# Two buffers for the transposed second norm, and a new table of stage times, in an eight-batch scan and expert block

## The chip, the core and the metric

The kernel runs on one core of a Trainium2 chip. The core's engines have queues of their own and run side by side: TensorE (PE) for matmuls and transposes, VectorE (DVE), ScalarE (ACT), GpSimd (POOL), and SyncE (SP), which issues the DMAs. They meet through semaphores. The time is device microseconds of one launch, the median of three runs.

## What is computed

Eight sequences of 1024 tokens and 256 channels go through a block of two layers. `mod` is a small product of `c` and gives six vectors per sequence.

```python
h = _layernorm(x) * (1 + ca) + sa
x = x + ga * _L0_attn_ref(h, ...)      # a selective scan
h = _layernorm(x) * (1 + cb) + sb      # the second norm
x = x + gb * _L0_ffn_ref(h, ...)       # 2 of 8 experts per token
```

The first layer is a recurrence over the tokens with 16 states per channel, whose decay and input are products of projections of `h`. The second layer takes a softmax over eight logits of each token, keeps the two largest as gates, and sums the gated outputs of the experts.

## The kernel before

The batches b = 0..7 are a pipeline. While DVE scans batch b, the first norm and the projections of b + 1 are made beside it, and the second norm, the routing and the experts of b - 1 follow. A half c is 512 tokens; a batch has 64 scan units u (half, state group q, channel block j and half hf of the channels).

The names of the steps, as the code and the texts below use them:

- Per unit: `exp` (ACT, L724: the decay, six buffers `av`), `mul` and `scan` (DVE, L976 and L989), and per four units `ch` (POOL, L1104: state by C). `y` (PE, L569) sums the states of eight units; `scan` waits for the `y` that frees its buffer.
- First norm: `stat`, `rstd`, `rsb`, `xh`, transposes `xT 0` (PE, L602, read by ACT at L740 into `hT`), the projection `wx` (PE, L611, read by ACT at L748 and L752), its remainder `S` (DVE, L997), `dl` and `sp` (step size), `dt` (POOL).
- Between the layers: `zs`, `z`, `zX` turn the scan's sums back and add them to x; `open` and `seed` prepare the next sums.
- Second norm and routing: `xh 1` (ACT, L866, into four blocks `XM`), `xT 1 b c hf` (PE, L602), whose read-out (ACT, L740) scales, shifts and writes `h2T`; `lg` (PE, L632, logits), read at L784; `lT` (PE, L637); `soft` and `top` (DVE, L1027 to L1047, 17 small instructions, with `softe` of ACT, L890, between); `gT` (PE, L641), read at L791; `gw` writes the gates out, `gl` loads them broadcast.
- Experts: 16 products `xg b c ep` (POOL, L1138: `h2T` times gates, two buffers), 16 steps `f b c ep` (PE, L676, with a bias at L684), `fE` (ACT, L839), `o` (PE, L647), `oX` (DVE, L1011), `out`.

The order on each engine's queue is not found by a scheduler at run time: each step is put at a planned time, which is the batch's start plus an entry of the table `AT` (in units of two scan units), all steps are sorted by it, and each engine runs its own in that order. Entries with the endings P, A and B hold for the second layer of batch 6 and of the two halves of batch 7, those with H and F for batches 0 and 1. So the table moves instructions and never changes their number. Most uses of PSUM between the engines share one bank (`MB`) one after another.

`h2T` has one buffer. The read-out of `xT 1 b c 0` therefore waits, besides for its transposes, until POOL has made the `xg` products of batch b - 1 that read the same half:

```python
if w == 1 and b >= 1 and hf == 0:
    act.wait_ge(s_xg, 16 * (b - 1) + 8 * (c + 1))
```

Of the kernel before, what the change touches and what calls it, by code (L numbers as in the profile page):

```python
# [11 lines left out]
NB, L, D, N, R, E = 8, 1024, 256, 16, 64, 8  # L12
P, BLK, CH = 128, 8, 512
# [5 lines left out]
HS, AS, XG, GL = 8, 6, 2, 2  # L19
# [3 lines left out]

AT = dict(exp=-0.93, mul=0.17, scan=0.35, ch=7.15, Bs=-2.04, y=7.82, stat0=-4.25, stat0s=0.64, rstd0=9.17,
          rsb0=0.36, xh0=13.42, xh0s=0.46, xT0=16.22, xT0h=1.57, xTs=3.3, rxT0=-0.03, wx=3.67, rwx=-0.24, S=-0.5,
          ldx=32.62, gam=43.66, dl0=21.77, dl1=32.96, dls=1.81, rdl=1.02, sp=1.37, dt=8.06, C=24.84, CS=3.7, rC=0.8,
          ddt=35.06, ddts=1.06, ddu=37.17, ddus=1.11, zs=4.19, ldx2=28.06, z=5.05, zX=-0.07, stat1=5.94, stat1s=0.11,
          rstd1=7.25, rsb1=0.65, xh1=9.87, xh1s=0.01, xh1g=3.26, xT1=10.52, xT1h=0.49, xT1s=2.82, rxT1=0.69, lg=14.05,  # L30
          rlg=1.0, lT=0.19, soft=0.37, softe=0.74, top=0.37, gT=1.19, rgT=0.76, gw=8.58, gr=27.83, xg=22.97, xgs=1.77,
          gl=-0.1, f=-3.07, fE=1.57, o=0.87, oX=1.02, out=10.31, md1=-4.98, gates=-3.01, ga=3.62, stat1A=6.6,
          stat1B=6.2, stat1sA=23.15, stat1sB=20.47, rstd1A=7.54, rstd1B=9.74, rsb1A=6.32, rsb1B=3.61, xh1A=13.39,
          xh1B=11.17, xh1sA=1.39, xh1sB=0.49, xh1gA=-7.2, xh1gB=20.35, xT1A=18.55, xT1B=13.48, xT1hA=0.31, xT1hB=0.37,
          xT1sA=39.7, xT1sB=-9.41, rxT1A=-0.39, rxT1B=-0.26, lgA=20.46, lgB=16.34, rlgA=2.04, rlgB=9.4, lTA=3.5,
          lTB=3.6, softA=2.5, softB=0.18, softeA=0.02, softeB=17.34, topA=3.5, topB=2.38, gTA=4.16, gTB=5.26,
          rgTA=2.45, rgTB=15.46, gwA=19.08, gwB=17.37, grA=48.41, grB=41.86, xgA=37.75, xgB=32.54, xgsA=1.16,
          xgsB=1.48, glA=-5.04, glB=-2.58, fA=-2.78, fB=-4.52, fEA=27.48, fEB=26.66, oA=5.19, oB=11.83, oXA=13.27,
          oXB=20.34, outA=19.42, outB=17.26, stat1P=5.08, stat1sP=0.25, rstd1P=6.9, rsb1P=2.55, xh1P=9.63, xh1sP=0.17,
          xh1gP=1.35, xT1P=9.96, xT1hP=0.17, xT1sP=3.42, rxT1P=1.48, lgP=14.25, rlgP=1.03, lTP=0.16, softP=0.61,  # L40
          softeP=0.62, topP=0.7, gTP=0.69, rgTP=1.88, gwP=9.87, grP=27.0, xgP=22.83, xgsP=1.78, glP=-2.97, fP=-2.19,
          fEP=0.88, oP=2.25, oXP=3.68, outP=25.65, rstd0H=-8.44, xh0H=1.09, xh0sH=0.87, xT0H=2.93, xT0hH=0.69,
          xTsH=18.34, rxT0H=-1.29, wxH=8.77, rwxH=-5.53, SH=4.08, dlsH=4.01, rdlH=-1.92, dtH=9.96, CH=30.92, CSH=0.62,
          rCH=-1.55, dl0H=15.33, ldxH=18.25, dduH=7.54, ddusH=1.02, stat0F=8.2, stat0sF=0.16, rstd0F=12.56,
          rsb0F=0.57, xh0F=14.3, xh0sF=0.39, rS=21.76, rSH=-7.38, seed=7.3, x=18.44, mean=15.87, prime=-10.79,
          early=3.6, earlyP=3.27, earlyA=37.77, earlyB=-34.85, halfH=10.01, bn0H=-3.41, rsb0H=6.24, sel=-32.03,
          mdr=-30.77, BsH=-9.2, we=-3.86, openY=0.88, openX=-1.52)

# [215 lines left out]
def adaln_block(nc, x, A_log, WxT, WdtT, b_dt, D_par, Wg, We, be, cT, wmod, out):  # L264
# [3 lines left out]
    with ExitStack() as ctx:  # L268
        def sb(name, shape, dt=F32):
            return ctx.enter_context(nc.sbuf_tensor(name, shape, dt))  # L270
# [274 lines left out]
        def _(pe):  # L545
# [40 lines left out]
            def shared(s):  # L586
# [117 lines left out]
        def _(act):  # L704
# [21 lines left out]
            def read_out(s):  # L726

                if s[0] == "xT":
# [330 lines left out]
        def _(pool):  # L1059
# [46 lines left out]
            for s in plan:  # L1106
# [22 lines left out]
                elif s[0] == "xg":  # L1129
# [43 lines left out]
```

## Time and profile before

| | |
|---|---|
| median of three runs | 1140.89 us (1138.8 to 1141.44) |
| the profiled execution's own span | 1135.8 us |
| DVE busy | 990.9 us, 87% |
| POOL busy | 934.9 us, 82% |
| PE busy | 917.4 us, 81% |
| ACT busy | 781.4 us, 69% |

The span runs from the first to the last instruction of one execution; the time of a run is some 5 us longer. Shares are of the whole span and mix three stages: a head of some 48 us, the scans up to about 1027 us, in which the busy digit of DVE is 9 in nearly each slice, and a tail in which PE makes the remaining expert steps. In a timeline row the columns are the start, the duration, engine, line and operation, and in brackets the idle time of the engine just before, with what ended it. All times are in us.

### The profile page before, as it was taken

To read this page: it belongs to the slowest core of one execution; us is meant where nothing else is said; L and a number is where in the kernel's file an instruction comes from. 1 tells how busy PE (TensorE), PEld (TensorE's weight loads), DVE (VectorE), ACT (ScalarE), POOL (GpSimd) and SP (SyncE) were. 2 spreads that over 40 slices of the span, in tenths; PEclk is the share of its full clock that TensorE was granted. 3 is DMA by queue.
4 is the path that set the end of the run, shared out by engine and by line. 5 is a ranking of instruction groups with operands and counts; after the bars stand their busy time and mean duration, and the time that the engine had idled before them with its cause. 6 is when DMAs were issued, how large, how long until landed. Compare 5 with 4: busy or idle time off the path is not lost. (4 is left out here: it accounts for less than half of the span.)

```text
span 1135.8 us, 14810 instructions
## 1 busy us (share of the span) xinstructions
PE 917.4 (81%) x4187; PEld 581.1 (51%) x4203; DVE 990.9 (87%) x1294; ACT 781.4 (69%) x1618; POOL 934.9 (82%) x373
## 2 busy tenths in 40 slices
PE   6336544699788988899879988899879988699998
PEld 4002111266555655456545656465536655366886
DVE  2799999999999999999999999999999999994200
ACT  5686789588967898588866897688867595442100
POOL 2376667699989999699988999799979998897553
PEclk9556665599999998899899998999889999899999
DMA  4925241627155534546174635556271716411222
GB/s 124 237 62 140 59 111 38 168 84 194 54 136 159 148 103 102 160 108 171 47 169 125 162 83 130 135 138 151 57 188 48 195 47 150 120 34 62 69 85 71
DMA packets 89793, 131.28 MB, mean 116 GB/s; under 512 B 13280, under 2 KB 73256, under 8 KB 89200
## 3 DMA queue, kind: packets, MB, share of 16 engines
q1 hardware_dynamic: 89712, 130.34, 44.8%
q8 instruction: 33, 0.54, 0.2%
q14 instruction: 48, 0.39, 0.1%
HBM read 54.50 MB, written 8.65 MB: 56 GB/s over the span
## 5 line engine op out<-in xcount | busy, mean ns | idle before, releaser
L1104 POOL TENSOR_TENSOR h<-h,Cr 128x2048 f32<-128x2048 f32 (+1 forms) x131 | 582.0, 4444 | 36.4 <-DVE h L989 13.1
L676 PE MATMUL ps<-xg,we 128*128 128x256 f32 x2048 | 492.5, 397 | 6.4 <-POOL xg L1138 3.6
L676 PEld LDWEIGHTS ps<-xg,we 128*128 128x128 f32 x2048 | 399.8, 199 | 88.6 <-issue 28.4
L724 ACT ACTIVATE av<-dd,An 128x512 f32<-128x512 f32 x512 | 351.0, 714 | 70.6 <-DVE h L989 64.4
L1138 POOL TENSOR_TENSOR xg<-h2T,gbc 128x1024 f32<-128x1024 f32 x128 | 303.3, 2372 | 59.0 <-PE ps L676 42.2
L976 DVE TENSOR_TENSOR ps<-ps,dd 128x512 f32<-128x512 f32 x512 | 326.4, 684 | 3.3 <-DMA dd<-src 2.8
L989 DVE TENSOR_TENSOR_SCAN h<-av,kept,ps 128x512 f32<-128x512 f32 x256 | 313.5, 1264 | 3.1 <-PE ps L569 2.5
L989 DVE TENSOR_TENSOR_SCAN h<-av,ps 128x512 f32<-128x512 f32 x256 | 298.0, 1204 | 11.1 <-PE ps L569 8.3
L569 PE MATMUL ps<-h,gam 128*32 128x512 f32 x1024 | 157.1, 741 | 53.6 <-POOL h L1104 25.2
L569 PEld LDWEIGHTS ps<-h,gam 128*32 128x32 f32 x1024 | 31.1, 124 | 134.4 <-issue 99.9
L1011 DVE TENSOR_TENSOR X<-ps,X 128x512 f32<-128x512 f32 x32 | 21.7, 679 | 64.1 <-PE ps L647 64.1
L1102 POOL COPY kept<-h 128x4 f32<-128x4 f32 x64 | 12.6, 197 | 74.0 <-DVE h L989 74.0
L839 ACT ACTIVATE z<-ps,md 128x256 f32<-128x256 f32 x64 | 26.3, 461 | 60.9 <-PE ps L647 30.8
L616 PE MATMUL ps<-rows,wrow 64*128 64x512 f32 x64 | 41.3, 732 | 20.5 <-ACT src L773 11.2
L647 PE MATMUL ps<-identf,z 128*128 128x128 f32 x128 | 23.5, 313 | 36.2 <-ACT z L839 27.3
L623 PE MATMUL ps<-S,sel 64*128 64x512 f32 x64 | 34.6, 546 | 19.7 <-DVE X L1011 6.7
L1120 POOL TENSOR_TENSOR src<-src,hT 128x1024 f32<-128x1024 f32 (+1 forms) x17 | 37.9, 2235 | 13.9 <-ACT src L760 13.9
L740 ACT ACTIVATE h2T<-ps,md 128x512 f32<-128x512 f32 x32 | 24.7, 773 | 32.5 <-PE ps L602 30.5
L623 PEld LDWEIGHTS ps<-S,sel 64*128 64x128 f32 x64 | 12.9, 204 | 64.1 <-issue 33.2
L866 ACT ACTIVATE XM<-X,rs 128x256 f32<-128x256 f32 x64 | 33.4, 589 | 14.7 <-DVE rs L922 14.7
L748 ACT ACTIVATE rows<-ps 64x512 f32<-64x512 f32 x16 | 9.4, 590 | 49.3 <-PE ps L611 49.3
L780 ACT ACTIVATE Cr<-ps 128x512 f32<-128x512 f32 x64 | 37.1, 583 | 8.8 <-PE ps L623 8.5
(105 smaller groups left out, 812.1 us busy)
## 6 DMA issues: line engine op xcount, KB each, us to landing
dd<-src SPq DMA_DIRECT2D x480, 128.0 KB, 2.4
gbc<-gates SPq DMA_DIRECT2D x128, 256.0 KB, 3.4
X<-in_x SPq DMA_DIRECT2D x8, 1024.0 KB, 6.9
out<-X SPq DMA_DIRECT2D x32, 256.0 KB, 3.5
XN<-in_x SPq DMA_DIRECT2D x7, 1024.0 KB, 7.3
dd<-src SPq DMA_DIRECT2D x16, 256.0 KB, 5.0
we<-in_We SPq DMA_DIRECT2D x2, 1024.0 KB, 10.8
XN<-in_x SPq DMA_DIRECT2D x2, 512.0 KB, 4.5
```

Source lines behind the costliest of these rows:

```text
L569: e = pe.matmul(ps[32 * j:32 * j + 32, Y + hf], gam[:, b % 2, 2 * j + hf], state(8 * g + 2 * j + hf), start=False, stop=(q == NQ - 1))
L616: e = pe.matmul(bk, wdt[:, hf * P:(hf + 1) * P], dtr[:, c * CH:(c + 1) * CH], start=True, stop=True)
L623: e = pe.matmul(bk, sel[R:P, NQ + q], S[R:P, b % 2, c * CH:(c + 1) * CH], start=True, stop=True)
L676: e = pe.matmul(bk[:, m * 256:(m + 1) * 256], we[:, hf, 2 * ep + e2, m * P:(m + 1) * P], xg[:, i % XG, e2, hf], start=(ep == e2 == m == hf ...
L724: act.activation(av[:, u % AS], step_of(u, 0), ACT.Exp, scale=An[:, 0, i:i + 1]).then_inc(s_a, 1)
L780: release(act.activation(Cr[:, q], mb(s), ACT.Copy), s)
L866: act.activation(xout, xin, ACT.Identity, bias=rs[:, w, 5, k:k + 1], scale=rs[:, w, 4, k:k + 1]).then_inc(s_xh[w], 1)
L976: dve.tensor_tensor(product(u), spread(u // 8), step_of(u, 1), ALU.mult).then_inc(s_bm, 1)
L989: dve.tensor_tensor_scan(state(u), av[:, u % AS], product(u), kept[:, u % 32:u % 32 + 1] if c else 0.0, ALU.mult, ALU.add).then_inc(s_scan, 1)
L1104: pool.tensor_tensor(hu, hu, Cr[:, q:q + 1].to_broadcast([P, n, CH]), ALU.mult).then_inc(s_ch, n)
L1120: pool.tensor_tensor(parts[1], parts[0], hT[:, b % 2, a:z, c * CH:(c + 1) * CH], ALU.mult).then_inc(s_dtu, 1)
L1138: pool.tensor_tensor(xg[:, i % XG], h2T[:, :, 256 * c:256 * c + 256].unsqueeze(1).to_broadcast([P, 2, 2, 256]), gbc[:, i % GL].unsqueeze(2 ...
```

## The change

`h2T` gets a second buffer. Batch b writes and reads buffer b mod 2, and the read-out waits for the products of batch b - 2 instead of b - 1. Every entry of the table `AT` that differs is a planned time; two lines of it stand for the rest.

```diff
-AT = dict(exp=-0.93, mul=0.17, scan=0.35, ch=7.15, Bs=-2.04, y=7.82, stat0=-4.25, stat0s=0.64, rstd0=9.17,
+AT = dict(exp=-0.83, mul=0.17, scan=0.35, ch=7.01, Bs=-2.46, y=7.71, stat0=-4.25, stat0s=0.64, rstd0=9.17, rsb0=1.01,
...
-        h2T = sb("h2T", [P, 2, L])
+        h2T = sb("h2T", [P, 2, 2, L])
...
-                            e = pe.matmul(bk[32 * j:32 * j + 32, 0:256], wgp[:, hf], h2T[:, hf, 256 * j:256 * j + 256],
+                            e = pe.matmul(bk[32 * j:32 * j + 32, 0:256], wgp[:, hf], h2T[:, b % 2, hf, 256 * j:256 * j + 256],
...
-                    if w == 1 and b >= 1 and hf == 0:
-                        act.wait_ge(s_xg, 16 * (b - 1) + 8 * (c + 1))
+                    if w == 1 and b >= 2 and hf == 0:
+                        act.wait_ge(s_xg, 16 * (b - 2) + 8 * (c + 1))
...
-                    dst = hT[:, b % 2, hf, c * CH:(c + 1) * CH] if w == 0 else h2T[:, hf, c * CH:(c + 1) * CH]
+                    dst = hT[:, b % 2, hf, c * CH:(c + 1) * CH] if w == 0 else h2T[:, b % 2, hf, c * CH:(c + 1) * CH]
...
-                    pool.tensor_tensor(xg[:, i % XG], h2T[:, :, 256 * c:256 * c + 256].unsqueeze(1).to_broadcast([P, 2, 2, 256]),
+                    pool.tensor_tensor(xg[:, i % XG], h2T[:, b % 2, :, 256 * c:256 * c + 256].unsqueeze(1).to_broadcast([P, 2, 2, 256]),
```

POOL's order stays as it was but for one pair (`ch 483` now stands between `xg 6 0 0` and `xg 6 0 1`). On the other engines single steps pass one or two neighbours, in the same places of each batch. Three places follow.

DVE, routing of batch 3, before (L976 `mul`, L989 `scan`, L1027 the first instruction of `soft`):

```order
L989 SCALAR_TENSOR_TENSOR h<-av,ps 128x512 x2
L976 TENSOR_TENSOR ps<-ps,dd 128x512 x2
L989 SCALAR_TENSOR_TENSOR h<-av,ps 128x512 x2
L1027 TENSOR_REDUCE gs<-ps 128x8
L1029 TENSOR_TENSOR pe_t<-ps,gs 128x64
```

And now:

```order
L989 SCALAR_TENSOR_TENSOR h<-av,ps 128x512 x2
L976 TENSOR_TENSOR ps<-ps,dd 128x512 x2
L989 SCALAR_TENSOR_TENSOR h<-av,ps 128x512
L1027 TENSOR_REDUCE gs<-ps 128x8
L1029 TENSOR_TENSOR pe_t<-ps,gs 128x64
```

`soft` and `top` stand one scan earlier; the scan that they passed follows behind the last of them (L1047). In the same way `oX b 2`, `oX b 3` and the second `S` of a batch pass one scan, and `oX b 0` two `mul`.

ACT, the same batch, from the reading of `lg` (L784) to that of `gT` (L791), before (L724 `exp`, L890 `softe`, L866 `xh` of the batch after next, L839 `fE 2 3`):

```order
L784 ACTIVATE gam<-ps 128x256
L724 ACTIVATE av<-dd,An 128x512
L890 ACTIVATE pe_t<-pe_t 128x64
L866 ACTIVATE XN<-XN,rs 128x256
L724 ACTIVATE av<-dd,An 128x512
L866 ACTIVATE XN<-XN,rs 128x256
L791 ACTIVATE G<-ps 64x128
L839 ACTIVATE z<-ps,md 128x256 x2
```

And now:

```order
L784 ACTIVATE gam<-ps 128x256
L724 ACTIVATE av<-dd,An 128x512
L866 ACTIVATE XN<-XN,rs 128x256
L890 ACTIVATE pe_t<-pe_t 128x64
L724 ACTIVATE av<-dd,An 128x512
L839 ACTIVATE z<-ps,md 128x256 x2
L866 ACTIVATE XN<-XN,rs 128x256
L724 ACTIVATE av<-dd,An 128x512
L791 ACTIVATE G<-ps 64x128
```

`fE 2 3` now stands in front of the reading of `gT 3`, with an `xh` and an `exp` between them. `fE b 0`, `fE b 1` and `fE b 2` each pass two `exp` forward as well; `seed` passes an `exp` and the `rstd` of the second norm.

PE, the tail, from `f 6 3 0` to `f 7 0 0`, before (L676 `f`, L602 `xT 1 7 1`, L647 `o`, L632 `lg 7 1`):

```order
L676 MATMUL ps<-xg,we 128x256 x8
L647 MATMUL ps<-identf,z 128x128 x4
L676 MATMUL ps<-xg,we 128x256 x8
L602 MATMUL ps<-identf,XM 128x128 x4
L676 MATMUL ps<-xg,we 128x256 x8
L602 MATMUL ps<-identf,XM 128x128 x4
L676 MATMUL ps<-xg,we 128x256 x8
L684 MATMUL ps<-rows,wrow 128x256 x2
L632 MATMUL ps<-h2T,wgp 32x256 x4
L647 MATMUL ps<-identf,z 128x128 x4
L676 MATMUL ps<-xg,we 128x256 x8
```

And now:

```order
L676 MATMUL ps<-xg,we 128x256 x8
L647 MATMUL ps<-identf,z 128x128 x4
L676 MATMUL ps<-xg,we 128x256 x24
L684 MATMUL ps<-rows,wrow 128x256 x2
L602 MATMUL ps<-identf,XM 128x128 x8
L676 MATMUL ps<-xg,we 128x256 x8
L632 MATMUL ps<-h2T,wgp 32x256 x4
L647 MATMUL ps<-identf,z 128x128 x4
```

Both transposes of the last half go behind the last `f` of batch 6. On DVE `rsb 1 7 1`, which they need, now precedes `oX 6 2`.

Two more moves: in the head, PE makes `wx 0 1` before the second modulation product `md 1` (it was behind it), DVE makes `S 0 1` between `gates` and the first `mul` (it was behind the fourth scan), and SP issues the 16 copies `ga` in front of the expert weights `we`. Where batch 6 hands over to the tail, SP's queue now has `gw 6`, `ddu 15 2`, `out 5 3`, `ddu 15 3`, `gl 6 0 0` in this order; before it was `ddu 15 2`, `gw 6`, `ddu 15 3`, `out 5 3`, `gl 6 0 0`. ACT reads `gT 6` one `exp` behind `fE 5 3`, before it was two.

## Rows read from the trace of the kernel before

**Rows 1.** The page: busy times, and the granted clock by slice.

```profile
PE 917.4 (81%) x4187; PEld 581.1 (51%) x4203; DVE 990.9 (87%) x1294; ACT 781.4 (69%) x1618; POOL 934.9 (82%) x373
PEclk9556665599999998899899998999889999899999
```

**Rows 2.** Windows: length, busy time (instructions) by engine, clock, DMA share, GB/s.

```profile
556.00:606.00 50.00, 42.90 (x196) 26.27 (x195) 45.66 (x66) 33.84 (x67) 41.06 (x17) 0.83 0.57 142
681.00:731.00 50.00, 41.64 (x206) 26.36 (x207) 48.36 (x71) 36.38 (x72) 43.50 (x18) 0.90 0.59 144
1034.00:1131.00 97.00, 93.99 (x454) 78.03 (x448) 13.85 (x49) 10.92 (x26) 52.19 (x23) 1.00 0.25 74
```

**Rows 3.** Waits of DVE, whole span: total, times, longest.

```profile
DVE gs L1027 <- PE ps L637: 20.0, 7, 16.6
DVE S L997 <- ACT S L752: 12.8, 5, 7.0
DVE h L989 <- PE ps L569: 10.8, 9, 2.1
```

**Rows 4.** ACT: the group of `exp` on the page; a wait of the read-out.

```profile
L724 ACT ACTIVATE av<-dd,An 128x512 f32<-128x512 f32 x512 | 351.0, 714 | 70.6 <-DVE h L989 64.4
...
ACT h2T L740 <- POOL xg L1138: 1.8, 1, 1.8
```

**Rows 5.** Timeline of DVE, routing of batch 3 and the first `S` after it.

```profile
571.55 2.33 DVE L989 TENSOR_TENSOR_SCAN h<-av,ps 128x512 f32<-128x512 f32 x2 [1.67 <-PE ps L569]
...
581.01 0.22 DVE L1027 TENSOR_REDUCE gs<-ps 128x8 f32<-128x64 f32 x1 [0.29 <-PE ps L637]
...
604.36 0.70 DVE L997 TENSOR_TENSOR S<-ps,S 32x512 fp32r<-32x512 f32 x1 [1.61 <-ACT S L752]
```

**Rows 6.** Timeline of DVE, the same places of batch 4.

```profile
706.25 0.22 DVE L1027 TENSOR_REDUCE gs<-ps 128x8 f32<-128x64 f32 x1 [0.96 <-PE ps L637]
...
727.77 0.70 DVE L997 TENSOR_TENSOR S<-ps,S 32x512 fp32r<-32x512 f32 x1
```

**Rows 7.** Timeline of PE: an `f` of batch 2, `y` of batch 4, `y` of batch 5.

```profile
558.08 6.64 PE L676 MATMUL ps<-xg,we 128*128 128x256 f32 x16
...
587.51 3.30 PE L569 MATMUL ps<-h,gam 128*32 128x512 f32 x16
...
713.32 1.92 PE L569 MATMUL ps<-h,gam 128*32 128x512 f32 x16
```

**Rows 8.** Timeline, batch 3: `fE 2 2` of ACT, the `o` behind it, the reading of `gT`.

```profile
554.82 0.81 ACT L839 ACTIVATE z<-ps,md 128x256 f32<-128x256 f32 x2
...
555.78 0.63 PE L647 MATMUL ps<-identf,z 128*128 128x128 f32 x4 [2.15 <-ACT z L839]
...
585.82 0.27 ACT L791 ACTIVATE G<-ps 64x128 f32<-64x128 f32 x1 [2.17 <-PE ps L641]
```

**Rows 9.** Timeline of the head: `gates`, the seventh `mul`, `gam`, the seventeenth `scan`.

```profile
27.61 0.22 DVE L951 COPY md<-ps 128x64 f32<-128x64 f32 x1 [7.43 <-PE ps L594]
...
46.59 1.30 DVE L976 TENSOR_TENSOR ps<-ps,dd 128x512 f32<-128x512 f32 x2 [1.57 <-DMA dd<-src]
...
62.54 0.63 POOL L1127 TENSOR_TENSOR gam<-mask,ga 128x256 f32<-128x256 f32 x1 [4.79 <-DMA ga<-md]
...
66.97 2.33 DVE L989 TENSOR_TENSOR_SCAN h<-av,ps 128x512 f32<-128x512 f32 x2 [1.58 <-PE ps L569]
```

**Rows 10.** Timeline, hand-over to the tail: SP issues `gl 6 0 0`, POOL waits with `xg 6 0 0`.

```profile
967.50 0.45 SPq L534 DMA_DIRECT2D gbc<-gates  x1
...
973.03 2.35 POOL L1138 TENSOR_TENSOR xg<-h2T,gbc 128x1024 f32<-128x1024 f32 x1 [3.34 <-DMA gbc<-gates]
```

**Rows 11.** Timeline of the tail: `xT 1 7 1 0`, its read-out, four `f` in a row.

```profile
1057.17 0.63 PE L602 MATMUL ps<-identf,XM 128*128 128x128 f32 x4 [0.88 <-ACT XM L866]
...
1058.82 0.78 ACT L740 ACTIVATE h2T<-ps,md 128x512 f32<-128x512 f32 x1 [1.80 <-POOL xg L1138]
...
1084.07 14.05 PE L676 MATMUL ps<-xg,we 128*128 128x256 f32 x64 [1.02 <-ACT z L839]
```

More of the change, by code:

```diff
@@ L21 @@
 BP, BQ, Y, FB, MB = 0, 2, 4, 6, 7
-AT = dict(exp=-0.93, mul=0.17, scan=0.35, ch=7.15, Bs=-2.04, y=7.82, stat0=-4.25, stat0s=0.64, rstd0=9.17,
[L27 to L47, printed above, removed]
@@ new lines @@
+AT = dict(exp=-0.83, mul=0.17, scan=0.35, ch=7.01, Bs=-2.46, y=7.71, stat0=-4.25, stat0s=0.64, rstd0=9.17, rsb0=1.01,
+          xh0=13.42, xh0s=0.46, xT0=16.21, xT0h=1.75, xTs=2.98, rxT0=-0.03, wx=3.58, rwx=-0.13, S=-0.4, ldx=32.62,
+          gam=43.66, dl0=21.7, dl1=32.96, dls=1.81, rdl=0.93, sp=1.37, dt=8.06, C=24.66, CS=3.79, rC=0.7, ddt=35.06,
+          ddts=0.34, ddu=35.62, ddus=1.11, zs=4.19, ldx2=27.34, z=4.92, zX=-0.07, stat1=5.94, stat1s=0.11, rstd1=7.25,
+          rsb1=0.65, xh1=9.87, xh1s=0.01, xh1g=3.26, xT1=10.52, xT1h=0.49, xT1s=2.82, rxT1=0.22, lg=13.83, rlg=0.66,
+          lT=0.19, soft=0.55, softe=0.74, top=0.57, gT=1.19, rgT=0.66, gw=8.44, gr=27.83, xg=22.87, xgs=1.77, gl=0.51,
+          f=-3.07, fE=0.85, o=1.05, oX=1.02, out=7.86, md1=-4.98, gates=-3.01, ga=3.62, stat1A=6.25, stat1B=6.2,
+          stat1sA=23.15, stat1sB=20.47, rstd1A=7.54, rstd1B=7.1, rsb1A=4.42, rsb1B=3.61, xh1A=12.06, xh1B=11.17,
+          xh1sA=1.1, xh1sB=0.49, xh1gA=-7.2, xh1gB=20.35, xT1A=16.25, xT1B=15.53, xT1hA=2.61, xT1hB=0.37, xT1sA=39.7,
+          xT1sB=-9.41, rxT1A=-0.39, rxT1B=0.68, lgA=20.46, lgB=16.6, rlgA=2.04, rlgB=9.4, lTA=3.5, lTB=3.6, softA=2.5,
+          softB=0.18, softeA=0.02, softeB=17.34, topA=3.5, topB=2.3, gTA=4.16, gTB=10.07, rgTA=2.45, rgTB=31.6,
+          gwA=19.08, gwB=26.01, grA=48.41, grB=46.92, xgA=34.7, xgB=56.22, xgsA=3.58, xgsB=1.48, glA=-5.04, glB=-2.58,
+          fA=-2.78, fB=20.58, fEA=27.48, fEB=26.66, oA=44.69, oB=11.83, oXA=13.27, oXB=20.34, outA=46.64, outB=17.26,
+          stat1P=4.6, stat1sP=0.16, rstd1P=6.34, rsb1P=2.55, xh1P=9.63, xh1sP=0.17, xh1gP=1.35, xT1P=9.09, xT1hP=0.49,
+          xT1sP=3.42, rxT1P=1.48, lgP=13.85, rlgP=1.03, lTP=0.16, softP=0.54, softeP=0.62, topP=0.7, gTP=1.47,
+          rgTP=0.46, gwP=7.14, grP=27, xgP=22.83, xgsP=1.76, glP=-2.97, fP=-1.82, fEP=0.79, oP=2.25, oXP=3.52,
+          outP=25.65, rstd0H=-19.2, xh0H=1.09, xh0sH=0.73, xT0H=4.25, xT0hH=0.69, xTsH=18.34, rxT0H=-1.29, wxH=3.42,
+          rwxH=0.33, SH=4.08, dlsH=4.01, rdlH=-1.92, dtH=9.96, CH=30.92, CSH=0.62, rCH=-1.55, dl0H=10.3, ldxH=18.25,
+          dduH=7.54, ddusH=1.02, stat0F=8.2, stat0sF=0.16, rstd0F=12.56, rsb0F=0.57, xh0F=14.3, xh0sF=0.39, rS=21.76,
+          rSH=-7.38, seed=6.98, x=18.44, mean=15.87, prime=-10.79, early=3.6, earlyP=2.38, earlyA=37.77,
+          earlyB=-34.85, halfH=24.62, bn0H=-4.63, rsb0H=6.24, sel=-32.03, mdr=-30.77, BsH=-9.2, we=6.79, openY=0.88,
+          openX=-1.52)
```

## The prediction, made before the run

> **What bounds the kernel now.** I read the page first, then the waits of DVE, then the timeline at each of them. DVE is busy 87% of the span and PE, POOL and ACT less [rows 1]. Between some 48 and 1027 us DVE hardly rests, so a change there is worth only what it takes from or adds to DVE's waits. These are few [rows 3]: on `lT` 20.0 us in 7 waits, of which one of 16.6 lies in the tail; on `S` 12.8 in 5, of which 7.0 lie in the head; on `y` 10.8 in 9. In the middle this leaves 3.4 + 5.8 + 10.8 = 20.0 us, less the 1.58 of the head, for seven batches. In the tail PE is busy 93.99 of 97 us [rows 2], and four `f` take 14.05 us without a pause [rows 11]: PE sets the end there.
>
> The waits of the middle come in two patterns. In the routing of batch 3 the `scan` waits 1.67 us for a `y`, `soft` 0.29 for `lT`, and `S` 1.61 [rows 5]: 3.6 in all. In batch 4 only `soft` waits, 0.96, and `S` has no wait [rows 6]. Batches 2 and 5 are like 3, and 1 like 4. The difference is PE's clock: the granted clock is 0.83 of 2.4 GHz in the stretch of batch 3 and 0.90 in that of batch 4 [rows 2]. One `f` took 6.64 us in the first, and the `y` behind `gT` 3.30, against 1.92 for that of batch 4 [rows 7], where PE ran at its upper level.
>
> **The wait that is removed.** The read-out of `xT 1` waited for POOL once in the whole span, 1.8 us [rows 4], in the tail [rows 11]. Everywhere else the products of the batch before were already made, and the second buffer alone frees nothing. So what counts is the new order. A rule of the Trainium skill speaks otherwise: its page "Perfetto Trace Analysis", section "Optimization Strategy", says that the same gap repeating on the engine that should be saturated can mean too few buffers. By that rule the 20 us of waits above might go; the rows put an end of PE or ACT on each of them and POOL's products on none, so I give it a small chance below.
>
> **Part by part.** No work is added or removed, so each term is a wait.
>
> *Head.* `md 1` goes behind `wx 0 1`, so `gates`, which starts at 27.61 [rows 9], starts some 6 us later, and `S 0 1` and the first `mul` follow it. But the seventh `mul` waits for a DMA until 46.59 [rows 9], and the copies in front of it don't move. Two `mul` and two `scan` take about 3.5 us (1.30 [rows 9] and 2.33 [rows 5], overlapping a little), so a start at 37 reaches the seventh `mul` at 47.5. I take +0.5 from 0 to +2. The copies `ga` go ahead of the two large loads `we`. POOL's `gam` waited 4.79 for them, and the seventeenth `scan` 1.58 for the `y` behind it [rows 9]; a few us earlier, that `y` ends in time. -1.5. **Head: -1.0** (-1.6 to +2).
>
> *The y in the routing.* `fE b 2` passes two `exp` of 0.714 us [rows 4]. ACT did not stand still before it, so PE had long given it its `f` [rows 8]. The `o` behind it waited 2.15 us for it [rows 8], and `oX` passes a scan (2.33 / 2 = 1.2 [rows 5]). So PE gets on 1.2 us earlier, and the wait of 1.67 falls to 0.5. -1.2 in batches 2, 3, 5, nothing in 1 and 4. What could hide this: the `f` behind it needs POOL's product, and that was there in time.
>
> *soft, one scan earlier.* DVE stands at `soft` 1.2 us sooner, and 1.2 more where `y` let it go. `lT` doesn't follow in full: its chain of `xh`, transposes, read-outs and `lg` now has a reading of C and an `exp`, each about 0.7, in the `xh` of the second half, but begins 1.2 earlier on PE; PE had been behind ACT by about 0.9 there. I take `lT` 0.8 earlier (bounds 0 and 1.5). The wait becomes 0.29 + 2.4 - 0.8 = 1.9, or +1.6 in the first pattern; in the second 0.96 + 1.2 - 1.2 = 0.96, no change. The scan that was passed is not lost: it fills DVE behind `top`.
>
> *S behind the routing.* DVE has this scan, 1.2 us, more to do between `top` and `S`. The chain to `S` (reading of `gT`, `o`, `y`, `xT 0`, `wx`, its reading) gets longer: `fE b 3`, an `xh` and an `exp` stand before the reading of `gT`, so `gT` is read 1.3 to 1.8 us later (0.81 [rows 8] for `fE`, 0.7 for the `exp`, something less for the `xh`, less the 0.3 to 0.8 that ACT waited on for `gT`); `o` needs the same bank and comes about 0.5 later, since it waited for `fE` anyway. The wait of 1.61 becomes 1.61 - 1.2 + 0.5 = 0.9, -0.7 in the first pattern; none in the second. `gw` is 1.3 later too, but `xg b 0 0` stands behind a `ch`, which covers it. The second `S` and the `oX` that pass a scan had about as much slack as they pass: +0.1 a batch.
>
> Per batch of the first pattern -1.2 + 1.6 - 0.7 = -0.3, three times, -0.5 for batch 0 (only its `S` waits), +0.1 for five: **middle -1.0**. Its bounds are -8.5 (batches 2, 3, 5 become like 4) and +8.
>
> *Hand-over.* `gT 6` is read one `exp` sooner and its chain gains some 1.2 us, 2 us in all for `gw 6`; but SP now issues four copies more between `gw 6` and `gl 6 0 0`, which left SP at 967.50 [rows 10]. It leaves at about the same time, and POOL, which waited 3.34 us for it until 973.03 [rows 10], starts no earlier. From there to the last `ch` POOL is nearly always busy; with `ch 483` ahead of `xg 6 0 1` one short pause of POOL may go. **-0.5** (-1.5 to +1.5).
>
> *Tail.* Three `f` in a row take the place of `f`, `xT`, `f`, `xT`, `f`. The idle 0.88 us before `xT 1 7 1 0` [rows 11] goes, since `rsb` and `xh` are done by then, and the two transposes cover `fE 6 3`, which `f 7 0 0` needs. The 1.02 us in front of `f 7 1 0` [rows 11] stays, but `gT 7 1` now fills 0.1 of it. The 1.80 us of the removed wait [rows 11] lay beside a running `f`. **-1.0** (-1.1 to +0.3, if `gl` behind the later `gw 7 1` comes late).
>
> **The sum.** -1.0 - 1.0 - 0.5 - 1.0 = -3.5 us against the span of 1135.8, which gives 1132.3; the runs lie 5.1 us above that span, so the median goes from 1140.9 to **1137.4**, 0.3% less. Own range 1134.5 to 1140.
>
> **The rivals.**
>
> 1. *The low clock spares batches 2, 3 and 5.* PE's waits in front of the slow `f` shrink by about 1 us, the 2.15 at `o` [rows 8] among them; if it then takes 3.5, as in the tail (14.05 / 4 [rows 11]), instead of 6.64 [rows 7], these batches wait like batch 4, 2.5 us less each: 1137.4 - 7.5 = 1130. Against it: the waits don't vanish. Chance 0.16.
>
> 2. *The order does nothing.* What `fE` and `oX` gain, `soft` gives back, and in the head and tail new waits stand where the old ones were: the change would not do what it is there for. 1140.5. Chance 0.20.
>
> 3. *soft waits out its scan.* If `lT` comes no earlier, since `xh` is held by ACT's two added instructions, DVE loses 1.2 + 0.25 in each of six batches, 8.7, and gets back 0.7 at four `S`, 2.8: +5.9 instead of -1.0, so 1144.3. It decides from `lT` less than about 0.4 us earlier. For it: DVE was already waiting there in all batches. Against it: PE's 1.2. Chance 0.12.
>
> 4. *The low clock takes all batches.* PE now waits some 0.9 us longer between `gT` and `o`; if the clock falls there in batches 0, 1 and 4 as well, two `y` cost 1.4 more each (3.30 - 1.92 [rows 7]): 3 x 2.8 = 8.4, less a little slack, 1145.5. The Trainium skill ("TensorE: Matmul & The Clock Gate", section "HAM oscillation — how this bites in real kernels") says that bursts of matmuls broken by waits begin at the low clock each time. The rows agree only in part: the `y` of 1.92 came out of the same order and ran at the upper level. Chance 0.12.
>
> 5. *The buffer was the cause after all*, as by the page's rule above: 20 us of waits and 2.5 of head, hand-over and tail, 1118. No row bears it out. Chance 0.02.
>
> **Chances.** The forecast has 0.38. About 0.2%, 2.3 us, is what a measurement of this kernel tells from no change, so the bounds are 1138.6 and 1143.2. Of the forecast's 0.38, 0.28 lies below 1138.6. Faster: 0.28 + 0.16 + 0.02 = 0.46; same: 0.10 + 0.20 = 0.30; slower: 0.24. The range for 8 in 10 takes in the forecast, rival 2 and the nearer parts of 1, 3 and 4: 1129.5 to 1145.5.
>
> **What would show it.** Right: waits of `y` before `soft` below 0.6 us; waits of `soft` for `lT` above 1 us in the batches where PE's clock fell, and of `S` below 1; no wait of 1.58 at the seventeenth `scan`; no idle PE before `xT 1 7 1 0`; `gl 6 0 0` within 1 us of 967.5 less what the middle gained. Wrong: waits of DVE in the middle over 26 us or under 12 in sum; a first `scan` whose delay is still there after the eighth; a POOL pause over 4 us before `xg 6 0 0`; another engine than PE setting the tail.

## The result and the profile after

The changed kernel takes 1135.31 us in the median of 20 runs (1127.74 to 1142.35), the kernel before 1139.46 of 20 (1137.98 to 1142.71). The ratio is 0.9952, with a 95% interval of 0.9934 to 0.997: 0.5% faster, some 5 us. The runs of the changed kernel spread over 15 us, those of before over 5.

The two profiled executions show none of this gain: both spans are 1135.8 us. The profiled execution of the changed kernel took 1138.15 us, longer than 15 of the 20, so it is read here for where the time lies, and a second profile of the same kernel (span 1133.4) stands beside it. The page of after: busy times, and the granted clock by slice [rows 1].

```profile
PE 928.0 (82%) x4187; PEld 579.0 (51%) x4203; DVE 988.4 (87%) x1294; ACT 779.1 (69%) x1618; POOL 935.3 (82%) x373
...
PEclk9566655598988988899898989898999999799999
```

Waits of DVE over the whole span of after (total, times, longest), against [rows 3]:

```profile
DVE gs L1027 <- PE ps L637: 26.5, 7, 20.7
...
DVE S L997 <- ACT S L752: 13.8, 12, 4.6
...
DVE h L989 <- PE ps L569: 1.6, 3, 0.6
```

The waits for `y` have nearly gone (10.8 to 1.6 us); those for `S` come 12 times instead of 5. Timeline of DVE in after, routing of batch 3 and the two `S` behind it, then `soft` and the second `S` of batch 4 [rows 5, 6]:

```profile
574.00 1.22 DVE L989 TENSOR_TENSOR_SCAN h<-av,ps 128x512 f32<-128x512 f32 x1 [0.58 <-PE ps L569]
...
583.46 0.22 DVE L1027 TENSOR_REDUCE gs<-ps 128x8 f32<-128x64 f32 x1 [1.40 <-PE ps L637]
...
607.29 0.70 DVE L997 TENSOR_TENSOR S<-ps,S 32x512 fp32r<-32x512 f32 x1 [1.06 <-ACT S L752]
...
620.72 0.70 DVE L997 TENSOR_TENSOR S<-ps,S 32x512 fp32r<-32x512 f32 x1 [0.85 <-ACT S L752]
...
707.93 0.20 DVE L1027 TENSOR_REDUCE gs<-ps 128x8 f32<-128x64 f32 x1
...
744.50 0.70 DVE L997 TENSOR_TENSOR S<-ps,S 32x512 fp32r<-32x512 f32 x1 [0.84 <-ACT S L752]
```

In batch 3 DVE waits 3.9 us in sum, before 3.6. PE there, in after: the `o` and C's product ahead of the last `f` of batch 2, that `f`, and the `o` and `y` behind `gT` [rows 7, 8]:

```profile
558.22 0.63 PE L647 MATMUL ps<-identf,z 128*128 128x128 f32 x4 [1.24 <-ACT z L839]
559.80 0.79 PE L623 MATMUL ps<-S,sel 64*128 64x512 f32 x1 [0.95 <-DVE X L1011]
560.52 6.65 PE L676 MATMUL ps<-xg,we 128*128 128x256 f32 x16
...
590.12 0.90 PE L647 MATMUL ps<-identf,z 128*128 128x128 f32 x4 [1.89 <-ACT G L791]
590.95 3.31 PE L569 MATMUL ps<-h,gam 128*32 128x512 f32 x16
```

The clock still falls: the `f` takes 6.65 us and the `y` 3.31, as before. The granted clock over this `f` was 0.55 (a row of windows, with the columns of [rows 2]):

```profile
560.50:567.20 6.70, 6.70 (x18) 5.15 (x17) 6.70 (x9) 5.88 (x16) 6.55 (x4) 0.55 0.38 120
```

Now the distance from one `soft` to the next, which is the length of a batch. In this profile of after it is 126.3 us (457.19 to 583.46) and 124.5 (to 707.93). The second profile of the same kernel, the same `soft` rows:

```profile
457.61 0.20 DVE L1027 TENSOR_REDUCE gs<-ps 128x8 f32<-128x64 f32 x1
583.08 0.23 DVE L1027 TENSOR_REDUCE gs<-ps 128x8 f32<-128x64 f32 x1 [0.54 <-PE ps L637]
706.64 0.20 DVE L1027 TENSOR_REDUCE gs<-ps 128x8 f32<-128x64 f32 x1
829.54 0.20 DVE L1027 TENSOR_REDUCE gs<-ps 128x8 f32<-128x64 f32 x1
```

They are 125.5, 123.6 and 122.9 us apart: the same program, with other waits of DVE. Where the distance was 123.6 or 122.9 us, and in the first profile 124.5, the `f` ahead of the routing took 3.72 us. One of them in the second profile, at a granted clock of 1.00:

```profile
685.57 3.72 PE L676 MATMUL ps<-xg,we 128*128 128x256 f32 x16
```

Where it was 126.3 and 125.5 us, this `f` took 6.65 and 5.41. The last scan ended at 1026.94 in the first profile and at 1022.41 in the second; before it was 1027.54. So the gain is that some batches run some 3 us shorter, those in which the clock stays up at this `f`, in some executions more than in others.

The hand-over in after, SP's issue of `gl 6 0 0` and POOL's first product [rows 10]; the tail, the two transposes of the last half and the long run of `f` [rows 11]:

```profile
969.58 0.53 SPq L534 DMA_DIRECT2D gbc<-gates  x1
...
973.52 2.37 POOL L1138 TENSOR_TENSOR xg<-h2T,gbc 128x1024 f32<-128x1024 f32 x1 [2.18 <-DVE h L989]
...
1065.04 1.09 PE L602 MATMUL ps<-identf,XM 128*128 128x128 f32 x8
...
1084.05 14.05 PE L676 MATMUL ps<-xg,we 128*128 128x256 f32 x64 [0.80 <-ACT z L839]
```

From the first product of batch 6 to the end of the span it is 162.8 us before, 162.3 in after and 163.9 in the second profile: what the middle gains up to that product arrives at the end, within about 1.6 us.

### The profile page after: what moved, and what is told of

Its sections match the earlier page's. It is cut to its first block and busy times, and to the rows that moved or that the text cites. A ratio compares the mean times of both kernels' runs of the same rounds, so it can differ in the third digit from the quotient of the medians.

```text
span 1135.8 us, 14816 instructions
## 1 busy us (share of the span) xinstructions
PE 928.0 (82%) x4187; PEld 579.0 (51%) x4203; DVE 988.4 (87%) x1294; ACT 779.1 (69%) x1618; POOL 935.3 (82%) x373
## 5 line engine op out<-in xcount | busy, mean ns | idle before, releaser
L676 PE MATMUL ps<-xg,we 128*128 128x256 f32 x2048 | 487.9, 394 | 5.5 <-POOL xg L1138 3.9
L676 PEld LDWEIGHTS ps<-xg,we 128*128 128x128 f32 x2048 | 396.1, 197 | 90.6 <-issue 23.6
L724 ACT ACTIVATE av<-dd,An 128x512 f32<-128x512 f32 x512 | 350.5, 713 | 50.5 <-DVE h L989 49.7
L976 DVE TENSOR_TENSOR ps<-ps,dd 128x512 f32<-128x512 f32 x512 | 325.9, 681 | 0.1
L989 DVE TENSOR_TENSOR_SCAN h<-av,kept,ps 128x512 f32<-128x512 f32 x256 | 314.1, 1264 | 1.1 <-PE ps L569 0.5
L989 DVE TENSOR_TENSOR_SCAN h<-av,ps 128x512 f32<-128x512 f32 x256 | 298.3, 1201 | 2.5 <-PE ps L569 1.1
L569 PE MATMUL ps<-h,gam 128*32 128x512 f32 x1024 | 160.4, 756 | 54.7 <-POOL h L1104 40.5
L839 ACT ACTIVATE z<-ps,md 128x256 f32<-128x256 f32 x64 | 26.6, 467 | 89.5 <-PE ps L647 44.9
L616 PE MATMUL ps<-rows,wrow 64*128 64x512 f32 x64 | 46.1, 811 | 19.7 <-ACT Cr L780 9.1
L647 PE MATMUL ps<-identf,z 128*128 128x128 f32 x128 | 24.6, 324 | 27.9 <-ACT z L839 12.4
L740 ACT ACTIVATE hT<-ps,md 128x512 f32<-128x512 f32 x32 | 24.8, 774 | 27.6 <-PE ps L602 27.5
```

The source lines that it names most:

```text
L569: e = pe.matmul(ps[32 * j:32 * j + 32, Y + hf], gam[:, b % 2, 2 * j + hf], state(8 * g + 2 * j + hf), start=False, stop=(q == NQ - 1))
L676: e = pe.matmul(bk[:, m * 256:(m + 1) * 256], we[:, hf, 2 * ep + e2, m * P:(m + 1) * P], xg[:, i % XG, e2, hf], start=(ep == e2 == m == hf ...
L724: act.activation(av[:, u % AS], step_of(u, 0), ACT.Exp, scale=An[:, 0, i:i + 1]).then_inc(s_a, 1)
L976: dve.tensor_tensor(product(u), spread(u // 8), step_of(u, 1), ALU.mult).then_inc(s_bm, 1)
L989: dve.tensor_tensor_scan(state(u), av[:, u % AS], product(u), kept[:, u % 32:u % 32 + 1] if c else 0.0, ALU.mult, ALU.add).then_inc(s_scan, 1)
```

## Experiments

My theory was that the order carries the gain (theory A); the rivals were the buffer, and chance with PE's clock.

**The changed kernel again.** No edit.

> The changed kernel once more, for a second profile of it. In the first profile four of the batches took 126.5, 126.6, 126.3 and 125.2 us from their first scan to that of the next batch, one took 123.7; the runs spread over 15 us. Theory A (PE's clock): the spread is the number of batches in which the granted clock falls in front of the last expert step of the routing, so a run that is some 3 us shorter or longer has one such batch fewer or more, and no batch has a length in between. Rival B: the spread lies elsewhere (head, hand-over, tail), and the batches repeat within 0.5 us.

1135.22 us in one run. The profile above bears theory A out but for one point: lengths of 125.5 us and the like occur where the pattern changes from one batch to the next. Where it repeats, it is 122.9 or some 126.3. Rival B holds in part as well: the head of this execution was 3.1 us longer than that of the first profile (last section).

**The buffer alone, and the order alone.** The first is the changed kernel with the old table:

```diff
-AT = dict(exp=-0.83, mul=0.17, scan=0.35, ch=7.01, Bs=-2.46, y=7.71, stat0=-4.25, stat0s=0.64, rstd0=9.17, rsb0=1.01,
+AT = dict(exp=-0.93, mul=0.17, scan=0.35, ch=7.15, Bs=-2.04, y=7.82, stat0=-4.25, stat0s=0.64, rstd0=9.17, rsb0=0.36,
...
```

The second is the kernel before, with one buffer and its wait on batch b - 1, and the new table:

```diff
-AT = dict(exp=-0.93, mul=0.17, scan=0.35, ch=7.15, Bs=-2.04, y=7.82, stat0=-4.25, stat0s=0.64, rstd0=9.17,
+AT = dict(exp=-0.83, mul=0.17, scan=0.35, ch=7.01, Bs=-2.46, y=7.71, stat0=-4.25, stat0s=0.64, rstd0=9.17, rsb0=1.01,
...
```

> The second buffer and the shorter wait alone, with the table of stage times of the kernel before. Theory A (the order carries the change): 0 us against the kernel before, within 0.5, and the same waits of DVE in the middle; at most the read-out in the tail that waited 1.8 us for POOL goes earlier, and nothing behind it. Rival (the buffer was the cause): at least half of the gain of the change, 2 us or more.

> The new table of stage times alone, with one buffer and the wait on the batch before. Theory A (the order carries the change): the whole gain, 4 to 6 us less than the kernel before, as both changes together. Rival (the order needs the buffer): POOL's products of the batch before now hold up the read-out of the second norm in some place, ACT waits there, and most of the gain is gone; the place would be the tail, where the wait stood before, for 1 to 2 us.

The buffer alone: 0.9986 (0.997 to 1.0002), nothing that can be told from no change. The order alone: 1.0148 (1.0116 to 1.0179), 17 us **slower**. Theory A falls: neither half carries the gain alone. In the run of the order alone, the wait of the read-out in all, one read-out, and the `soft` behind it:

```profile
ACT h2T L740 <- POOL xg L1138: 11.2, 6, 4.6
...
580.66 0.78 ACT L740 ACTIVATE h2T<-ps,md 128x512 f32<-128x512 f32 x1 [3.35 <-POOL xg L1138]
...
586.57 0.23 DVE L1027 TENSOR_REDUCE gs<-ps 128x8 f32<-128x64 f32 x1 [3.19 <-PE ps L637]
```

The wait stands in the middle, not in the tail where I had put the rival's. Why the trace of before had not shown it: there POOL's last product of batch 2 and the read-out of the second half of batch 3 were

```profile
572.00 2.38 POOL L1138 TENSOR_TENSOR xg<-h2T,gbc 128x1024 f32<-128x1024 f32 x1
...
576.22 0.77 ACT L740 ACTIVATE h2T<-ps,md 128x512 f32<-128x512 f32 x1
```

so the buffer came free 1.84 us ahead of its use. For the second half of batches 1 to 6 of before this margin was 0.30 to 1.84 us, and the smallest, 0.62 and 0.30, stood in batches 1 and 4, ahead of whose routing the `f` was fastest (5.0 to 5.1 us against 6.4 to 6.6): no wait, and nearly no room. What the order adds to the buffer shows at the `f`: with the buffer alone it took 4.99 to 6.63 us, in no batch 3.72. In a batch of after at the short length the read-out comes ahead of the product that it would have had to wait for:

```profile
702.43 0.78 ACT L740 ACTIVATE h2T<-ps,md 128x512 f32<-128x512 f32 x1 [0.48 <-PE ps L602]
702.89 2.36 POOL L1138 TENSOR_TENSOR xg<-h2T,gbc 128x1024 f32<-128x1024 f32 x1
```

**Work in PE's idle time.** Matmuls of zeros, added to sums that are open at that time:

```diff
+            def filler(n):
+                for _ in range(n):
+                    pe.matmul(ps[:, Y], nil[:, 0:P], nil[:], start=False, stop=False)
...
+                if s[0] == "o" and s[1] < 6 and s[2] >= 2:
+                    filler(5)
                 if s[0] in SHARED:
                     shared(s)
+                    if s[0] == "o" and s[1] < 6 and s[2] == 2:
+                        filler(3)
+                    if s[:2] == ("xT", 0) and s[2] >= 2 and s[3:] != (1, 1):
+                        filler(2)
```

> The changed kernel with matmuls of zeros added on PE where it idles in the routing: five in front of the last two transposes of the experts' sums in each of batches 0 to 5, three behind the first of these, and two behind each of three of the transposes of the first norm. They add zeros to the sums, 0.2 us each at the upper clock. Theory A (PE's idle time ahead of them lowers the clock, and the low clock costs the 2.5 us that the batches of 126 us are longer than that of 123.7): the clock no longer falls there, the expert step of 6.65 us takes 3.7, and the kernel is 4 to 10 us faster than the changed kernel's median, with less spread. Rival (the clock falls whatever PE does, or it costs nothing): no change, or up to 3 us slower from the added matmuls.

0.9876 (0.9851 to 0.9901), 1127.4 us: 8 us less than the changed kernel, spread 1126.2 to 1130.0. PE at the same place as above, one batch earlier (L692 are the added matmuls):

```profile
426.40 1.25 PE L692 MATMUL ps<-nil 128*128 128x512 bf16 x5
427.73 0.63 PE L647 MATMUL ps<-identf,z 128*128 128x128 f32 x4
428.20 0.81 PE L692 MATMUL ps<-nil 128*128 128x512 bf16 x3
429.14 0.49 PE L623 MATMUL ps<-S,sel 64*128 64x512 f32 x1
429.56 3.72 PE L676 MATMUL ps<-xg,we 128*128 128x256 f32 x16
```

The granted clock over this `f`:

```profile
429.50:433.30 3.80, 3.80 (x18) 3.04 (x17) 3.80 (x5) 3.77 (x9) 3.80 (x2) 1.00 0.44 138
```

The `f` takes 3.72 us, ahead of the routing of each of batches 1 to 5, and `soft` comes every 122.9 us. So the idle time in front of it had let the clock fall, as theory A says. But idle time is not enough for it: in front of the `f` of 3.72 us in the second profile of after, PE idled as long (1.26 and 0.78 us) as in front of the one of 5.41. What else decides is open.

**The same on the kernel before, and with the buffer alone.** The same edit, on the kernel before, and on the changed kernel with the old table.

> The kernel before with the same added matmuls of zeros in the same places of PE's order (five in front of the last two transposes of the experts' sums of batches 0 to 5, and the others). Theory A (idle time of PE lowers the clock, in both orders, and the change's own gain is another one): the four batches of 126 us come down to some 123.5, so 1131 to 1133, and the changed kernel with the same matmuls, 1127.4, stays 3.5 to 5.5 us ahead. Rival (the change gains by a better lot with the clock alone): both kernels with the added matmuls come out within 1.5 us of each other.

> The second buffer and the shorter wait with the old table, and the 19 added matmuls of zeros per batch in PE's idle places. With one buffer and the old table the same matmuls gave nothing: the read-out of the second half then waited 1.9 us for POOL's last product in each of five batches. Theory B (the buffer is the limit that the slow clock had hidden): this wait is gone, the batches take 122.9 to 123.7 us, and the time is 1128 to 1132, most of the way to 1127.4. Rival (the new order is what lets the batches run at that pace): ACT or DVE waits in another place instead, and the time is 1136 to 1141.

On the kernel before the matmuls give nothing: 1.0001 (0.9977 to 1.0025). With the second buffer and the old table they give **0.9859 (0.9838 to 0.988), 1123.6 us**, the shortest time of all; the interval overlaps that of the changed kernel with the same matmuls. The old order with one buffer, ACT's waits at the read-out over the span, then one of them, PE's idle time behind it and DVE's wait:

```profile
ACT h2T L751 <- POOL xg L1149: 12.8, 7, 2.4
...
576.74 0.78 ACT L751 ACTIVATE h2T<-ps,md 128x512 f32<-128x512 f32 x1 [1.94 <-POOL xg L1149]
...
577.57 0.66 PE L602 MATMUL ps<-identf,XM 128*128 128x128 f32 x4 [3.09 <-ACT h2T L751]
...
582.65 0.23 DVE L1038 TENSOR_REDUCE gs<-ps 128x8 f32<-128x64 f32 x1 [2.02 <-PE ps L637]
```

With two buffers, the same order and the same matmuls, read-out and product:

```profile
568.52 2.37 POOL L1149 TENSOR_TENSOR xg<-h2T,gbc 128x1024 f32<-128x1024 f32 x1
569.46 0.77 ACT L751 ACTIVATE h2T<-ps,md 128x512 f32<-128x512 f32 x1
```

The read-out comes 1.4 us before the product ends, and waits for nothing. So before, PE's slow `f` and the single buffer limited the same stretch one behind the other: take either away alone and the other holds the batch at its length. With both gone no run tells the old order from the new one. With one buffer the `soft` behind that of 582.65 stood at

```profile
708.91 0.23 DVE L1038 TENSOR_REDUCE gs<-ps 128x8 f32<-128x64 f32 x1 [1.99 <-PE ps L637]
```

126.3 us later, though its `f` too took 3.72. With two the distance is 122.3:

```profile
575.31 0.19 DVE L1038 TENSOR_REDUCE gs<-ps 128x8 f32<-128x64 f32 x1
697.64 0.20 DVE L1038 TENSOR_REDUCE gs<-ps 128x8 f32<-128x64 f32 x1
```

**The same matmuls where PE is busy.** 19 per batch, in front of the second to fourth `f` of the second quarter.

```diff
                 elif s[0] == "f":
+                    if s[1] < 6 and s[2] == 1 and s[3]:
+                        filler(6 + (s[3] == 3))
                     expert(s)
```

> The changed kernel with as many added matmuls of zeros per batch, 19, but in front of the second to fourth expert step of the second quarter of batches 0 to 5, where PE has no idle time. Theory A (only work in PE's idle time keeps the clock up): no gain, 1135 to 1139, the spread as wide as that of the changed kernel, and the expert step behind the third transposes of the sums still takes 6.6 us in most batches. Rival (any shift of PE's work against the clock's own beat changes the lot): 1127 to 1131 as with the matmuls in the idle places.

1.02 (1.0174 to 1.0225), 1164.6 us. No gain, as theory A says, so it is not any shift of PE's work that helps; the `f` behind the third transposes took 5.3 to 5.4 us in each batch, less than the 6.6 that I had named, but the clock still fell there. And I had given it 0 to 4 us and it costs 29: PE has nothing to spare there, and all the later steps of the batch move. `soft` comes every 129.7 us:

```profile
590.96 0.22 DVE L1034 TENSOR_REDUCE gs<-ps 128x8 f32<-128x64 f32 x1 [0.55 <-PE ps L637]
720.66 0.23 DVE L1034 TENSOR_REDUCE gs<-ps 128x8 f32<-128x64 f32 x1 [0.54 <-PE ps L637]
```

**Fewer and more of them.** Only the 8 around `o b 2`:

```diff
-                if s[0] == "o" and s[1] < 6 and s[2] >= 2:
+                if s[0] == "o" and s[1] < 6 and s[2] == 2:
...
-                    if s[:2] == ("xT", 0) and s[2] >= 2 and s[3:] != (1, 1):
-                        filler(2)
```

And 10 more, around the other `o` and a step-size product:

```diff
-                if s[0] == "o" and s[1] < 6 and s[2] >= 2:
-                    filler(5)
+                if s[0] == "o" and s[1] < 6:
+                    filler(5 if s[2] else 3)
+                if s[0] == "dl" and s[1] >= 2 and s[2:] == (1, 0):
+                    filler(2)
```

> The changed kernel with only the first 8 of the 19 added matmuls per batch, those around the third transposes of the experts' sums. Theory A (two idle places count, the one ahead of the last expert step and the one behind the gates' transposes): the expert step takes 3.7 us again, but the clock falls behind the gates' transposes in most batches, the sums there take 3 us or more, S waits 0.5 to 1, and the time is 1129 to 1133. Rival (only the first place counts): 1127.4 within 1 us.

> The changed kernel with the 19 added matmuls per batch and ten more: three in front of the first transposes of the experts' sums, five in front of the second, and two in front of the step-size product of the second half. In the kernel with 19 the clock still fell there, an expert step took 5.6 us, and DVE waited 0.64 us for the transposed sums in each batch. Theory A (idle time of PE lowers the clock): the step takes 3.7 us, the 0.64 goes in five batches, 1124 to 1126. Rival (the added matmuls now delay PE's own work as the 19 in the busy place did, 4 to 6 us per batch): slower than 1127.4 by 1 us or more.

1128.0 us (0.9889, 0.9871 to 0.9906) and 1126.2 (0.9874, 0.9855 to 0.9894), against 1127.4 with 19. The rival holds for the first: the place ahead of the last `f` is what counts, as far as the intervals tell. The second tells nothing apart.

**The head's and the end's entries as before.** On the changed kernel with the 19 matmuls, the entries with H and that of the expert weights, or those with P, A and B, have their old values.

```diff
-rstd0H=-19.2
+rstd0H=-8.44
...
-we=6.79
+we=-3.86
```

```diff
-stat1P=4.6
+stat1P=5.08
...
-fB=20.58
+fB=-4.52
...
```

> The changed kernel with the added matmuls in PE's idle places, and the entries of the table for the head (those with H, and the expert weights) as they were before. Theory A (my term for the head, 1.0 us): 1128.4, 0.5 to 2 us more than 1127.4, with the wait of the seventeenth scan for its sums back. Rival (the head's gain is lost again, since the gates come later): within 0.5 us of 1127.4.

> The changed kernel with the added matmuls in PE's idle places, and the entries of the table for batch 6 and the two halves of batch 7 (P, A and B) as they were before. Theory A (hand-over 0.5 and tail 1.0, as I had sized them): 1128.9, 1 to 2 us more than 1127.4; the idle PE of 0.9 us before the first transposes of the last half is back. Rival (most of the change's gain is at the end, since batch 6 has its gates earlier and POOL starts the last products earlier): 1130 to 1132, with the first product of batch 6 later by 2 us or more.

The head: 1127.62 us against 1127.40, so no gain from it can be told. The end: 1138.3, 11 us more, but the run does not size the end: with the old entries of batch 6 among the new ones of batch 5, ACT has `fE 5 3` in front of its reading of `lg 6`, and waits for the `f`, and `soft` behind it. The rows of ACT and DVE:

```profile
947.45 0.84 ACT L850 ACTIVATE z<-ps,md 128x256 f32<-128x256 f32 x2 [5.35 <-PE ps L684]
...
949.15 0.23 DVE L1038 TENSOR_REDUCE gs<-ps 128x8 f32<-128x64 f32 x1 [5.34 <-PE ps L637]
```

The entries of the two stages belong together, and what those of the end are worth stays open.

**The second `S` one scan later**, on the changed kernel, without added matmuls.

```diff
-        put(s + AT["wx" + hd] + AT["S" + hd], "S", b, c)
+        put(s + AT["wx" + hd] + AT["S" + hd] + (0.1 if b >= 2 and c else 0), "S", b, c)
```

> The changed kernel without added matmuls, and the second S of each batch one scan later, where it was before. In the batches of 126 us DVE waited 0.85 us for it. Theory A (my term of 0.1 us a batch for this move was too small, and it is 0.85 in each slow batch): 1131 to 1133, with no wait at the second S. Rival (what the second S gives up is waited for in the next place): 1135 within 1 us. The spread over some 10 us stays in both.

1.0027 (1.0011 to 1.0042), 1144.5 us: slower than both kernels, which neither theory had. The wait of 0.85 is gone, but the first `S` of a batch waits longer, the `f` took 5.2 to 5.3 us in each of batches 1 to 5, so that none ran short, and four times in a row `soft` follows `soft` in 126.2 to 126.4 us. Three rows of DVE:

```profile
454.21 0.22 DVE L1027 TENSOR_REDUCE gs<-ps 128x8 f32<-128x64 f32 x1 [0.86 <-PE ps L637]
...
605.57 0.70 DVE L997 TENSOR_TENSOR S<-ps,S 32x512 fp32r<-32x512 f32 x1 [1.48 <-ACT S L752]
...
706.85 0.23 DVE L1027 TENSOR_REDUCE gs<-ps 128x8 f32<-128x64 f32 x1 [0.89 <-PE ps L637]
```

The two `soft` are 252.6 us apart, 126.3 a batch, as in the long batches of after. A wait of DVE that was taken out of such a batch came back elsewhere in it.

The runs together, as ratios to the kernel before:

| | old table | new table |
|---|---|---|
| one buffer | 1 | 1.0148 (1.0116 to 1.0179) |
| two buffers | 0.9986 (0.997 to 1.0002) | 0.9952 (0.9934 to 0.997) |
| one buffer, PE's idle time filled | 1.0001 (0.9977 to 1.0025) | not run |
| two buffers, PE's idle time filled | 0.9859 (0.9838 to 0.988) | 0.9876 (0.9851 to 0.9901) |

## Why the prediction was right, and for what wrong reason

The forecast of 1137.4 us was near (1135.3 measured; 0.3% less was forecast, 0.5% less measured), and that was luck. It took the clock's pattern as fixed and added up waits inside it; the gain came from batches in which the pattern changed, with the second buffer to let them run short. Point by point:

- *"... the second buffer alone frees nothing. So what counts is the new order."* The first sentence is measured (0.9986), the second is the step that failed. I took a wait that does not show as a limit that is not there. The margin at the read-out was 0.30 to 1.84 us, and the new order and a faster PE both ask for more: 17 us lost with one buffer in the first case, the whole gain of 16 us lost in the second. My fifth rival, "the buffer was the cause after all", at 1118 us with a chance of 0.02, pointed at what the buffer makes possible (1123.6), but that takes PE's idle time filled as well. The rule of the Trainium skill ("Perfetto Trace Analysis", "Optimization Strategy"), that a repeating gap on the engine that should be saturated can mean too few buffers, I had set aside since no row named POOL's products. By that rule the buffer was worth a trial; the runs agree in part: the buffer alone left the gaps of the middle nearly as they were (DVE waited 18.0 us between 48 and 1028 us, before 19.9), and a row that named it came only when PE got faster (1.94 us).
- *The clock in two patterns, and rival 1.* That the low clock makes the difference of the batches was right, and the run with the filled idle time shows it: `f` 3.72 us instead of 6.65, 8 us for the whole. The changed kernel takes this path by itself in some batches of some executions (`f` of 3.72 us), which is rival 1 in part: its shortest runs, 1127.7 to 1129.5, are below the 1130 that I gave it. The Trainium skill ("TensorE: Matmul & The Clock Gate", "HAM oscillation — how this bites in real kernels") says of a kernel whose bursts are broken by DMA waits of some microseconds each that every burst starts at the low clock. The trace agrees only in part: here shorter waits, 1.24 and 0.95 us, stood in front of an `f` at a granted clock of 0.55, and waits of 1.26 and 0.78 in front of one at 1.00. Rival 4 names the rule without that condition. What decides in an execution which batches run short was not tried; the chance with the clock is argued from two profiles of one kernel.
- *y in the routing*, 1.67 to 0.5: measured 0.58, right. *soft*, 0.29 to 1.9: measured 1.40 in batch 3; right in kind. *S*, 1.61 to 0.9: measured 1.06, near, though my sign was below 1.
- *The second `S`*, +0.1 a batch: mis-sized. It waited 0.85 in five batches of the first profile. But putting it back gained nothing, which shows that my whole way of adding waits inside a batch is at fault here: in the long batches they trade with each other.
- *Middle, -1.0.* Between 48 and 1028 us DVE's waits fell from 19.9 to 18.5 in the first profile, near the forecast, but not where I had it: 5.9 us of waits in batches 0 and 7 went, and in batches 1 to 6, which the term is made of, the waits rose from 14.0 to 18.4 (in the second profile they fell to 10.6). So the first scan of batch 7 came 3.3 us later than before (905.2 against 901.9), and in the second profile 1.2 earlier (900.7). Also, 0.7 of the 3.4 us that I had counted as waits on `lT` in the middle lies in the tail.
- *Hand-over, -0.5.* From the first scan of batch 7 to the `soft` of batch 6 the changed kernel needed 51.6 us instead of 54.9, since a `y` no longer holds it up by 2.1 and `soft` stands one scan earlier; so the `soft` came at 956.8 before and in after, though the batch had begun 3.3 later. `gl 6 0 0` left SP at 969.58, 2.1 us later than [rows 10], though `gw 6` left 0.4 earlier: the copies between them cost 2.5 us more, about what I had taken. Counted from the first scan of batch 7, which takes out what the middle gained or lost, `gl` left 1.2 us earlier than before, and 0.8 earlier in the second profile: close to the sign of within 1 us. POOL began 0.5 us later.
- *Tail, -1.0.* From the first `f` behind the last scan (1027.35 before, 1028.16 after) to the last one's end (1129.09 and 1129.07) it took 0.8 us less. The idle 0.88 us before `xT 1 7 1 0` is gone. Right.
- *Head, -1.0.* Not there: 0.2 us, less than can be told. The 1.58 us at the seventeenth scan is gone in after, but in the run with the old table and two buffers it is not there either. It belonged to one execution: in that run the gates came at 32.94 us, not at 27.61 [rows 9], since `md 1` took 6.99 us instead of 5.04, and the seventeenth scan did not wait.
- *From the span to the median.* I added 5.1 us, the distance of before's span to the median. The changed kernel's runs lie 1.7 to 3.4 us over their own spans, so the profiled execution of before must have been one of its shortest, some 1138 us. With 2.35, that of after's profiled run, my span of 1132.3 would have given 1134.7.

## What to carry to other kernels

A buffer whose wait never shows can still be the limit: read the margin between the last use of it and the next write, not only the wait, and ask what a faster neighbour would do to that margin. Where two limits follow each other closely, each change alone measures as nothing or as a loss, and only the pair of them tells; and a profile of one execution says little when the runs of a kernel spread more widely than those of the one before. If PE idles for a microsecond or two in front of its longest steps, a few matmuls of zeros into an open sum are worth a trial; here they paid only together with the second buffer.

## What the runs showed of the hardware

- Eight added matmuls of 0.25 us (1.25 for five) in each of six batches, put in PE's idle time, made the changed kernel 7 us faster; 19 of them where PE was busy made it 29 us slower than the same kernel without.
- Where batches repeat, they take 122.9, 126.3 or 129.7 us in kernels with quite different waits (the one with filled idle time, the one with `S` later, the one with matmuls in the busy place). The shortest kernel doesn't keep to them: its batches come at 121.2 to 123.3. Steps of 3.4 us are larger than most waits that make them up. That the clock's pattern repeats with the batch is seen; why these lengths, stays open.
- In the head the same 32 products of `md 1` took 3.75 us in the first profile of after and 6.83 in the second, at the same place of the same program:

```profile
30.64 3.75 PE L594 MATMUL ps<-cc,h 128*128 128x8 f32 x32
```

```profile
30.67 6.83 PE L594 MATMUL ps<-cc,h 128*128 128x8 f32 x32
```

The second took 1.8 times as long, and `gates` came 3.1 us later behind it; at the first scan of batch 1 this difference was still there (154.2 against 157.3). In the first the granted clock over the 32 products was 0.95, and it was 0.50 from 38 to 60 us. The record of the clock in the second profile begins only at 67.0 us, and the views give 1.00 for what lies before it, so they do not show the level there. But the same products behind `md 1` take the same time in both, at 0.50 in the first and without a record in the second:

```profile
40.48 2.07 PE L616 MATMUL ps<-rows,wrow 64*128 64x512 f32 x2 [0.69 <-ACT Cr L780]
```

```profile
43.60 2.07 PE L616 MATMUL ps<-rows,wrow 64*128 64x512 f32 x2 [0.69 <-ACT Cr L780]
```

So the second `md 1` most likely ran at the lower level of the clock; the record does not show it.
